# Rounding in the quantizer: six compare-and-subtract rounds replaced by adding and subtracting 2^23

## The diff under test

In `quant` a value lies in qs(2) (scaled and shifted by 16.5), and six rounds with 32, 16, 8, 4, 2 and 1 take the whole part off it, so that the fraction in (0, 1] is left; then 0.5 is subtracted. Now 2^23 is added and subtracted, which rounds the value to a whole number, that number is subtracted from the value, and one compare and one combined operation turn the difference into the same result. The first of the new steps writes to a new buffer of 1024 elements per partition, and the arena is made smaller for it.

```diff
-        CAP = 52736
+        CAP = 51800
...
+        qint = es.enter_context(nc.sbuf_tensor("qint", [128, 1024],
+                                               mybir.dt.int32))
+        qintf = qint.bitcast(F32)
...
             t = dve(lambda e: e.tensor_scalar(qs(2), qs(2), 16.5, None, OP.add),
                     waits=[t])
-            for kk in [32.0, 16.0, 8.0, 4.0, 2.0, 1.0]:
-                t = dve(lambda e, kk=kk: e.tensor_scalar(qs(0), qs(2), kk, kk,
-                                                         OP.is_gt, OP.mult), waits=[t])
-                t = dve(lambda e: e.tensor_tensor(qs(2), qs(2), qs(0), OP.subtract),
-                        waits=[t])
+            t = dve(lambda e: e.tensor_scalar(qintf[:], qs(2), 8388608.0, None,
+                                              OP.add), waits=[t])
+            t = dve(lambda e: e.tensor_scalar(qs(0), qintf[:], 8388608.0, None,
+                                              OP.subtract), waits=[t])
+            t = dve(lambda e: e.tensor_tensor(qs(0), qs(2), qs(0), OP.subtract),
+                    waits=[t])
+            t = dve(lambda e: e.tensor_scalar(qs(2), qs(0), 0.0, None,
+                                              OP.is_le), waits=[t])
+            t = dve(lambda e: e.scalar_tensor_tensor(qs(2), qs(2), -0.5, qs(0),
+                                                     OP.add, OP.add), waits=[t])
...
-            t = dve(lambda e: e.tensor_scalar(qs(2), qs(2), 0.5, None, OP.subtract),
-                    waits=[t])
```

## The program it belongs to

```python
def _mx_quantize(t, eps=1e-30):                 # blocks of 32 along the row
    blocks = t.reshape(rows, K // 32, 32)
    scales = jnp.maximum(jnp.max(jnp.abs(blocks), axis=-1) / 7.5, eps)
    q = _nearest_on_grid(blocks / scales[..., None], _GRID)   # FP6 E2M3, a tie goes to the lower value
    return (q, scales)

xq, xs = _mx_quantize(x2)
wq, ws = _mx_quantize(w2)
xd = (xq * xs[..., None]).reshape(x2.shape)
wd = (wq * ws[..., None]).reshape(w2.shape)
out = xd @ wd.T + bias
```

## Where the time went without the edit

| | |
|---|---|
| time (median of 2 runs) | 5410.42 us (5410.08 to 5410.76) |
| profiled execution: its time, its span | 5444.02 us, 5442.5 us |
| TensorE matmul busy | 3209.1 us (59%) |
| VectorE busy | 1461.0 us (27%) |
| ScalarE busy | 604.4 us (11%) |
| L350, the compare of the loop (144 times) | 100.0 us busy, 694 ns each |
| L352, the subtract of the loop (144 times) | 176.4 us busy, 1225 ns each |
| mean granted TensorE clock of the core shown | 0.702 |
| granted clock, 2700 to 3700, 3700 to 4700, 4700 to 5440 us | 0.77, 0.76, 0.78 |
| TensorE matmul busy in those three stretches | 720.0, 709.6, 506.6 us |

### Profiler output for the unedited kernel

One profiled execution on the slowest core, in us unless ns is written; L12 is line 12 of the kernel. 1 busy time (PEld: TensorE's weight loads), 2 busy tenths in 40 slices (PEclk: granted clock), 3 DMA queues, 4 the chain that ended last, 5 costly groups with the idle time before them and its releaser, 6 DMA issues.

```text
span 5442.5 us, 62400 instructions; the slowest of 8 cores (5377.8 to 5442.5 us)
## 1 busy us (share of the span) xinstructions
PE 3209.1 (59%) x26098; PEld 2379.3 (44%) x26098; DVE 1461.0 (27%) x2501; ACT 604.4 (11%) x589; POOL 85.2 (2%) x164
## 2 busy tenths in 40 slices
PE   0555367777500035356777777677776777673777
PEld 0333246555300012122366666456664466363677
DVE  7322421111377777773100000100001100203100
ACT  0000000000000000000033333213332133030000
POOL 0000000000000000000000000000000000001111
PEclk6555576677655567677687777778777787685789
DMA  3111200000000000000000000000000000000122
GB/s 123 46 39 35 93 31 8 12 12 12 16 12 12 16 11 24 16 31 23 1 1 1 1 1 1 1 1 1 1 1 1 1 1 1 16 1 20 51 70 63
DMA packets 53164, 110.40 MB, mean 20 GB/s; under 512 B 8790, under 2 KB 27030, under 8 KB 52888
## 3 DMA queue, kind: packets, MB, share of 16 engines
q1 hardware_dynamic: 47768, 97.89, 5.5%
q0 software_dynamic: 5120, 8.53, 0.6%
HBM read 89.48 MB, written 16.78 MB: 20 GB/s over the span
## 4 chain that ended last, share of the span: by engine, by line
PE 54%; DVE 24%; issue 11%; ACT 6%; DMA 3%; SPq 1%; DVEq 1%; POOL 0%; ACTq 0%; POOLq 0%
PE psA L146 30%; PE psB L146 19%; ACT arena L856 6%; PE psA L151 5%; DVE arena L352 3%; DMA arena<-xown 2%; DVE arena L350 2%; DVE arena L482 1%; DVE arena L377 1%; DVE arena L375 1%; DVEq L103 1%; SPq L139 1%; DVE arena L380 1%; DVE arena L684 1%; DVE arena L544 1%
## 5 line engine op out<-in xcount | busy, mean ns | idle before, releaser
L146 PE MATMUL psA<-arena 32*128 32x128 f32 (+5 forms) x15616 | 1647.0, 333 | 340.0 <-DVE arena L928 102.3
L146 PE MATMUL psB<-arena 128*64 128x128 f32 (+4 forms) x9810 | 1306.9, 387 | 746.7 <-ACT arena L856 504.5
L146 PEld LDWEIGHTS psA<-arena 32*128 32x128 f32 (+4 forms) x15616 | 1344.8, 227 | 672.8 <-issue 637.3
L146 PEld LDWEIGHTS psB<-arena 128*64 128x64 f32 (+4 forms) x9810 | 929.5, 190 | 1068.0 <-issue 1054.1
L151 PE MATMUL psA<-arena 128*128 128x128 f32 (+1 forms) x608 | 265.1, 436 | 1100.7 <-DVE arena L365 652.7
L856 ACT ACTIVATE arena<-psA,arena 128x1024 f32<-128x1024 f32 x544 | 580.6, 1112 | 1600.2 <-PE psA L146 1600.2
L151 PEld LDWEIGHTS psA<-arena 128*128 128x128 f32 (+1 forms) x608 | 107.0, 176 | 1259.8 <-issue 1259.8
L888 DVE TENSOR_TENSOR arena<-psB,arena 128x1024 f32<-128x1024 f32 x24 | 29.4, 1225 | 1056.8 <-PE psB L146 1056.8
L884 DVE COPY arena<-psB 128x1024 f32<-128x1024 f32 x16 | 19.6, 1225 | 781.1 <-PE psB L146 781.1
L352 DVE TENSOR_TENSOR arena<-arena 128x1024 f32<-128x1024 f32 x144 | 176.4, 1225 | 15.3 <-DVE arena L350 0.5
L767 ACT ACTIVATE arena<-psA,arena 16x1024 f32<-16x1024 f32 x4 | 4.4, 1108 | 1258.3 <-PE psA L146 1258.3
(11 more groups left out here) (75 smaller groups left out, 926.8 us busy)
## 6 DMA issues: line engine op xcount, KB each, us to landing
arena<-xb SPq DMA_DIRECT2D x64, 512.0 KB, 3.3
arena<-xown SPq DMA_DIRECT2D x64, 512.0 KB, 3.4
out<-arena SPq DMA_DIRECT2D x32, 256.0 KB, 2.1
arena<-out POOLq DMA_DIRECT2D x128, 64.0 KB, 2.6
out<-arena SPq DMA_DIRECT2D x128, 64.0 KB, 2.0
arena<-wq SPq DMA_DIRECT2D x8, 512.0 KB, 9.1
arena<-fw SPq DMA_DIRECT2D x8, 512.0 KB, 3.2
arena<-wop SPq DMA_DIRECT2D x8, 512.0 KB, 4.9
```

What stands on the lines that cost most here:

```text
L146: lambda e: e.matmul(out, lhsT, rhs, start=start, stop=stop, tile_position=tp, skip_group_check=skipg),
```

## Expected

In the feed-forward stage VectorE's serial quant chain was taken to set the pace, with TensorE idle until it ends; 153 us on 18 tiles plus about 40 us on six gave 5410 - 193 = 5217 us, range 5190 to 5245 us.

## Measured

The edit saved 3.6% of the run time.

The kernel after is faster: ratio of its times to those of before 0.9641, 95% interval 0.9603 to 0.9679. On the 5410.42 us of before that is 5410.42 x 0.9641 = 5216 us; its fastest execution took 5209.49 us.

A forecast was written before the change was run, and what follows sets the result against it.

The forecast's parts named there:

- The price of an instruction: In quant's serial VectorE chain: 0.80 us per tensor_scalar, 1.33 us per two-tensor operation; 13.58 us out, 5.06 in, 8.52 saved per tile.
- 18 tiles in full, 153 us: Feed-forward tiles where nothing beside quant could take over as the limit: 18 x 8.52 = 153 us saved.
- Six tiles beside a batch, 40 us: x tiles beside 72 matmuls: first saves nothing, other five wait 6.44 to 8.77 us after the batch; about 40 us saved.
- Loads and stores beside those batches: Feed-forward stage: loads of x have a whole tile of slack and stores stay as they are; no cost counted.
- The sum: Whole kernel: 153 + 40 = 193 us saved, and 5410 - 193 = 5217 us.
- The way it could have gone wrong: Later stages: TensorE clock granted at 0.69, not 0.77, adds some 224 us, giving about 5441 us; chance of slower 0.02.

## Looking back

### Why the prediction was right

The main cause: each of the 24 calls of quant, the VectorE routine that rounds a tile, lost 13.58 us of VectorE instructions (six compare-and-subtract rounds and a subtract) and got 5.06 us of new ones, which is 8.52 us less, and in the feed-forward stage TensorE sits waiting for quant's last instruction. Those waits fell from 652.7 to 460.5 us, by 192.2 us, and the stage from 1112.6 to 916.9 us on the core shown. With the old loop put back on all tiles and everything else as in the kernel after, they were 653.3 us and the time was that of before (ratio 1.0041, interval 0.9997 to 1.0086).

- **The price of an instruction.** The forecast took 0.80 us for a tensor_scalar and 1.33 us for an operation on two tensors, duration and gap together, and so 5.06 us for the five new steps. The trace after has exactly that, 1956.80 to 1961.86. The tensor_scalar is the cheaper one: 694 against 1225 ns on the same 1024 elements per partition. The Trainium skill, "VectorE: DVE Perf Modes", section "The perf-mode tier table", lists 2x for a float32 tensor_scalar within SBUF and 1x for a float32 tensor_tensor; the trace agrees in the order (694 and 1225 ns, a factor of 1.77).
- **18 tiles in full, 153 us.** It was forecast that nothing else takes over as the limit on the 8 weight tiles and on the 10 tiles of x with no matmul batch beside them. With the loop put back on the weight tiles alone the stage grew by 69.1 us, where 8 x 8.52 = 68 were forecast. No run changed the ten x tiles alone; their waits are 33.80 to 34.16 us before and 25.28 to 25.64 us after, and the waits on all 18 tiles fell by 154.6 us.
- **Six tiles beside a batch, 40 us.** It was forecast that the first gives nothing, since its batch of 72 matmuls, some 35 us, ends after quant anyway, and the other five about 8 us each until quant and batch nearly end together. From the kernel before to the kernel after the waits on these five fell by 37.6 us. With the loop put back on the six alone TensorE waited 40.8 us more for quant, none of it behind the first batch. With the rounding left out altogether, a further 5.06 us per tile, the waits fell by 94.0 us and not by 121: on these six only 2.9 us of waits are left in all, and a next cut pays only on the 18 others.
- **Loads and stores beside those batches.** The forecast gave the loads of x a whole tile of slack and left the stores as they were. On these five tiles the loads have no slack, before or after: the program issues a tile's load behind the four stores of the batch just copied out, and VectorE stands idle for it. Rows of the queue that issues both (SPq, that of SyncE) and of VectorE's first step on such a tile, kernel before:

```profile
2035.80 4.00 SPq L139 DMA_DIRECT2D out<-arena  x4
2039.90 0.90 SPq L139 DMA_DIRECT2D arena<-xown  x2
2044.55 0.75 DVE L312 TENSOR_SCALAR arena<-arena 128x1024 f32<-128x1024 f32 x1 [5.21 <-DMA arena<-xown]
```

These waits for a load come to 25.3 us over the five tiles before and 24.7 us after, so the mistake cost the forecast nothing. They are part of why quant ends behind the batch here: it begins 8.73 us after its batch (2044.55 against 2035.82), where on the first of the six it begins 0.23 us ahead (1951.12 against 1951.35). VectorE's waits for the stores rose from 13.3 to 17.0 us on the core shown. On the tile that waited 6.44 us for quant before, where the forecast left no wait, the store wait went from 1.84 to 4.24 us (the last row here, kernel after), and 1.72 us of waiting for quant stayed.

```profile
2057.33 1.31 DVE L659 COPY arena<-psB 128x512 f32<-128x512 f32 x2 [4.24 <-DMA out<-arena]
```

- **The sum.** 193 us and 5217 us were forecast; 0.9641 x 5410.42 = 5216 us came out. An agreement to 1 us is luck: the interval of the ratio runs from 5196 to 5237 us, and two small errors nearly cancel. On the five tiles the waits gave 37.6 us and not 40. What the sum did not have is that transposes directly behind a batch run on the faster clock: in the kernel after the first three to five on such a tile took 0.30 to 0.33 us instead of 0.45, at a granted clock of 1.00 instead of 0.50, which adds some 3 us over five tiles and covers most of the 195.7 - 192.2 = 3.5 us left over.
- **The way it could have gone wrong.** A lower granted clock in the later stages (0.69 in place of 0.77) was named as the way to a slower kernel. On the core shown the clock behind the stage was 0.76 before and 0.77 after, so it did not fall. The profiled spans differ by 232.4 us, more than the change gave: before, the core shown had a granted clock of 0.70 in the query stage, where another core of the same execution had 0.74 and the core shown had 0.74 after. A pair of profiled spans alone would have overrated the change by almost a fifth (36.7 us on 195.7).

### What to carry to other kernels

A VectorE chain in which every step waits for the last is priced by instruction count and kind, start to start, and its saving can be read as the wait of the engine behind it, tile by tile. Where another engine works beside the chain, count only the wait that is left after that engine has finished: here, before the change, 6.44 to 8.77 us on five tiles and nothing on one. Look also at when the chain begins: on those five tiles it began late, behind a load that waited its turn after four stores, and no run tried the load ahead of them. After such a cut, look for the tiles where the two now end together, since a next cut pays only on the others (18 of 24 here).

### What the runs showed of the hardware

The gap between dependent VectorE instructions was 0.10 to 0.11 us behind a step of 0.69 us and behind one of 1.23 us alike (starts at 1956.00, 1956.80, 1957.60, 1958.40, 1959.73 and 1960.53 in the timeline after), so many short steps pay it most often.

TensorE's clock showed in single transposes. Right behind a batch of 72 matmuls, with a wait of 1.72 us or less between, the first three to six took 0.30 to 0.33 us at a granted clock of 1.00 and the rest 0.44 to 0.45 us at 0.50 (one took 0.41), and behind the waits of 6.44 to 9.74 us all eight took 0.44 to 0.45 us, as they do on the tiles without a batch. The Trainium skill, "TensorE: Matmul & The Clock Gate", section "What's actually happening", names 2.4 GHz for a busy array and 1.2 GHz for an idle one; the trace agrees, with 1.00 and 0.50 of full clock, but the whole instruction does not halve: 0.30 against 0.45 us. That VectorE's shorter chain lets TensorE keep the faster clock for some transposes was not expected; it is worth about 3 us here.
